# One ring of four PSUM banks for the maxima and the work of the change of halves

### Which function is being tuned?

```python
def _ln(x, g, b):
    m = jnp.mean(x, axis=-1, keepdims=True)
    v = jnp.mean(jnp.square(x - m), axis=-1, keepdims=True)
    return (x - m) * jax.lax.rsqrt(v + EPS) * g + b

def _attn(x, ctx, wq, wk, wv, wo, bo, heads):
    ...
    sim = jnp.einsum('bhid,bhjd->bhij', q, k) * scale
    a = jax.nn.softmax(sim, axis=-1)
    out = jnp.einsum('bhij,bhjd->bhid', a, v)
    out = out.transpose(0, 2, 1, 3).reshape(b, n, heads * dh)
    return out @ wo + bo
...
h1 = _ln(x, n1_g, n1_b)
x = _attn(h1, h1, q1, k1, v1, o1_w, o1_b, heads) + x
h2 = _ln(x, n2_g, n2_b)
x = _attn(h2, context, q2, k2, v2, o2_w, o2_b, heads) + x
h3 = _ln(x, n3_g, n3_b)
proj = h3 @ ff_w1 + ff_b1
a, g = jnp.split(proj, 2, axis=-1)
ff = a * jax.nn.gelu(g, approximate=False) @ ff_w2 + ff_b2
return ff + x
```

### Which lines change?

Bank DB joins the ring, which now has four banks, and every step of the change of halves of the first three phases (both turns back to features, both projections, the features) takes the next bank of the ring, where the turns back, the first projection and the first two features took DB. A step waits for the reader of the turn four places before it. The first user of DB in the ring waits for the first values. One bank of values at the start moves from DB to OB, and the memset of OB that VectorE did is gone. The last phase keeps DB and OB.

```diff
@@ -48,6 +48,7 @@
 ROWS = STACK + 1
 ST, SM, OB, DB = 0, 3, 6, 7
 RING = 3
+TURN_BANKS = (SM, SM + 1, SM + 2, DB)
 ACC = (ST, OB)
 FB, FRING = 2, 4
 STORED = 2
@@ -386,31 +387,45 @@
                 turns.append(("maxima", maxima_group(i)))
             for q, at in ways(i, pair):
                 turns += [("turn", NG * q + g) for g in range(STORED, NG) if at == PE_AT[f"turn {g}"] and q < 3]
-                turns += [("project", q)] * (at == PE_AT["project 1"] and q < 3)
-                turns += [("features", 1 + q)] * (at == PE_AT["features 2"] and q < 3)
+                turns += [("by feature", q, c) for c in (1, 2) if at == PE_AT[f"by feature {c}"] and q < 3]
+                turns += [("project", q, t) for t in range(HT) if at == PE_AT[f"project {t}"] and q < 3]
+                turns += [("features 01", 1 + q)] * (at == PE_AT["features 01"] and q < 3)
+                turns += [("features 2", 1 + q)] * (at == PE_AT["features 2"] and q < 3)
                 turns += [("tile", f"q{q}{w}") for w in "ABC" if at == PE_AT["tile " + w] and q < 2]
     turn_of = {t: n for n, t in enumerate(turns)}
 
     def turn_bank(*turn):
-        return SM + turn_of[turn] % RING
-
-    def turn_wait(*turn):
-
-        n = turn_of[turn] - RING
-        if n < 0:
-            return None
-        kind, k, *qt = turns[n]
+        return TURN_BANKS[turn_of[turn] % len(TURN_BANKS)]
+
+    def turn_done(n):
+
+        kind, k, *rest = turns[n]
         if kind == "smax":
-            return smax_used, 2 * k + qt[0] + 1
+            return smax_used, 2 * k + rest[0] + 1
         if kind == "maxima":
             return mt_evac, k + 1
         if kind == "turn":
             return tok_scaled, scaled_value(k)
+        if kind == "by feature":
+            return on_split[rest[0]], k + 1
         if kind == "project":
-            return res_done, HT * (k + 1)
-        if kind == "features":
+            return res_done, HT * k + rest[0] + 1
+        if kind == "features 01":
+            return whole_ready, h_value(k, 1)
+        if kind == "features 2":
             return whole_ready, h_value(k, DC - 1)
         return sq_lo, TILES.index(k) + 1
+
+    def turn_wait(*turn):
+
+        n = turn_of[turn] - len(TURN_BANKS)
+        if n >= 0:
+            return turn_done(n)
+        return (v_evac, 1) if turn_bank(*turn) == DB else None
+
+    def last_turn_in_db():
+
+        return turn_done(max(n for n in range(len(turns)) if TURN_BANKS[n % len(TURN_BANKS)] == DB))
 
     def scores_bank(i, pair):
         return ST + (2 * i + pair) % RING
@@ -424,8 +439,12 @@
         if e == 0:
             return ps[:, (1, 2, OB)[c], :]
         if c < DC - 1:
-            return db_half(c)
-        return ps[:, turn_bank("features", e) if e < 4 else OB, 0:HALF]
+            return ps[:, turn_bank("features 01", e), c * HALF:c * HALF + HALF] if e < 4 else db_half(c)
+        return ps[:, turn_bank("features 2", e) if e < 4 else OB, 0:HALF]
+
+    def by_feature_in(q, c):
+
+        return ps[:, turn_bank("by feature", q, c), 0:HALF] if q < 3 else db_half(c - 1)
 
     def turned_in(G):
 
@@ -440,7 +459,7 @@
 
     def projected_in(q, t):
 
-        return ps[:, DB if t == 0 else turn_bank("project", q) if q < 3 else OB, 0:D]
+        return ps[:, turn_bank("project", q, t) if q < 3 else (DB, OB)[t], 0:D]
 
     def tile_in(t):
 
@@ -459,7 +478,7 @@
         return xn[:, T % HT, :] if e else xn_start[:, T, :]
 
     def values_bank(a, t):
-        return ((DB, OB, 0, 1), (2, DB, 0, 1))[a][t]
+        return ((DB, OB, 0, 1), (2, OB, 0, 1))[a][t]
 
     def wqk_part(engine, c):
         return engine.tensor_tensor(wqk1l[:, c, :], wqk1r[:, c, :], wqk1h[:, c, :], ALU.subtract)
@@ -570,7 +589,7 @@
             if kt == 0:
                 if g == 0 and p % 2 == 0:
                     pe.wait_ge(v_evac, NT * (p // 2) + NT)
-                pe.wait_ge(consts_made, 3)
+                pe.wait_ge(consts_made, 2)
                 if G:
                     pe.wait_ge(o_evac, G)
             pe.wait_ge(exp_done, 2 * (GH * G + GH - 1) + kt // 2 + 1)
@@ -605,7 +624,7 @@
             pe.wait_ge(*free)
             pe.wait_ge(tok_scaled, scaled_value(NG * q + min(2 * c + 1, LAST)))
             for qt in range(HT):
-                ins = nc.tensor.transpose(db_half(c - 1)[:, qt * P:qt * P + P],
+                ins = nc.tensor.transpose(by_feature_in(q, c)[:, qt * P:qt * P + P],
                                           tokens_of(c)[:, qt, :, :, :].rearrange("p k j d -> p (k j d)"), ident[:, :])
             ins.then_inc(by_feature, 1)
             return on_split[c], q + 1
@@ -647,7 +666,7 @@
         f["v3"] = values(0, 3, f["kB"])
         smax(3, 0), smax(3, 1)
         f["w0"] = values(1, 0, f["qkC"])
-        f["w1"] = values(1, 1, f["v0"])
+        f["w1"] = values(1, 1, f["v1"])
         maxima(0)
         smax(4, 0), smax(4, 1)
         f["w2"] = values(1, 2, f["v2"])
@@ -655,7 +674,6 @@
         f["w3"] = values(1, 3, f["v3"])
         smax(6, 0), smax(6, 1)
         pe.wait_ge(v_evac, 2 * NT)
-        free = f["w1"]
 
         def pair_of(r, f, sides=(1, 0)):
 
@@ -679,29 +697,27 @@
                             products(part(wah, cols), part(wal, cols), part(h1, toks), part(h2, toks), DC),
                             False).then_inc(ag_ready, 1)
 
-        def next_half(q, at, free):
+        def next_half(q, at):
 
             for g in range(STORED, NG):
                 if at == PE_AT[f"turn {g}"] and q < 3:
                     turn(NG * q + g, turn_wait("turn", NG * q + g))
             for c in (1, 2):
                 if at == PE_AT[f"by feature {c}"]:
-                    free = turn_back(q, c, free)
-            if at == PE_AT["project 0"]:
-                free = project(q, 0, free)
-            if at == PE_AT["project 1"]:
-                project(q, 1, turn_wait("project", q))
+                    turn_back(q, c, turn_wait("by feature", q, c))
+            for t in range(HT):
+                if at == PE_AT[f"project {t}"]:
+                    project(q, t, turn_wait("project", q, t))
             if at == PE_AT["features 01"]:
-                transposes(1 + q, 0, free)
-                free = transposes(1 + q, 1, None)
+                transposes(1 + q, 0, turn_wait("features 01", 1 + q))
+                transposes(1 + q, 1, None)
             if at == PE_AT["features 2"]:
-                transposes(1 + q, 2, turn_wait("features", 1 + q))
+                transposes(1 + q, 2, turn_wait("features 2", 1 + q))
             tiles = [f"q{q}{w}" for w in "ABC" if at == PE_AT["tile " + w] and q < 2]
             for t in tiles:
                 tile_start(t)
             for t in tiles:
                 tile_end(t)
-            return free
 
         for i in range(SLOTS):
             for pair in range(2):
@@ -715,7 +731,7 @@
                 if pair == MAXIMA_AT and maxima_group(i):
                     maxima(maxima_group(i))
                 for q, at in ways(i, pair):
-                    free = next_half(q, at, free)
+                    next_half(q, at)
                 if (i, pair) in FF_FIRST_AT:
                     k = FF_FIRST_AT.index((i, pair))
                     pair_of(0, k // 2, (1 - k % 2,))
@@ -739,6 +755,7 @@
                 if f == MC - 1:
                     ins.then_inc(acc_ready, 1)
 
+        free = last_turn_in_db()
         for n in range(2 * MC):
             if n < MC:
                 pair_of(0, n, {0: (), 1: (0,)}.get(n, (1, 0)))
@@ -833,7 +850,7 @@
             act.wait_ge(*((by_feature, 2 * q + c) if c else (on_scaled, q + 1)))
             if q:
                 act.wait_ge(oproj_ready, HT * q)
-            nc.scalar.activation(onh[:, c, :], db_half(c - 1) if c else ot[:, :],
+            nc.scalar.activation(onh[:, c, :], by_feature_in(q, c) if c else ot[:, :],
                                  ACT.Copy).then_inc(on_rounded[c], 1)
 
         def wa_part(k):
@@ -1019,10 +1036,10 @@
 
             dve.wait_ge(on_rounded[c], q + 1)
             if c == LAST // 2:
-                nc.vector.tensor_tensor(onh[R64:P, c, :], db_half(c - 1)[R64:P, :], onh[R64:P, c, :],
+                nc.vector.tensor_tensor(onh[R64:P, c, :], by_feature_in(q, c)[R64:P, :], onh[R64:P, c, :],
                                         ALU.subtract).then_inc(on_split[c], 1)
             else:
-                nc.vector.tensor_tensor(onl[:, c, :], db_half(c - 1), onh[:, c, :], ALU.subtract).then_inc(on_split[c], 1)
+                nc.vector.tensor_tensor(onl[:, c, :], by_feature_in(q, c), onh[:, c, :], ALU.subtract).then_inc(on_split[c], 1)
 
         def residual(q, t):
             T = HT * (q % 2) + t
@@ -1061,8 +1078,6 @@
         tile("qkC")
         for i in range(1, AHEAD):
             smax(i, 0), smax(i, 1)
-        dve.wait_ge(v_evac, 2)
-        nc.vector.memset(ps[:, OB, 0:HALF], 0.0).then_inc(consts_made, 1)
         dve.wait_ge(stacked["kA"][1], 16 * 3)
```

### What does the profiler show before the change?

How to read it: one execution, slowest core, us unless ns; L and a number is a source line. 1 busy time by engine, 2 the same in 40 slices (tenths; PEclk the granted TensorE clock), 3 DMA queues, 4 the chain that set the end, 5 groups by cost and what they waited for, 6 DMA issues and landing times.

```text
span 283.4 us, 6573 instructions; the slowest of 8 cores (279.5 to 283.4 us)
## 1 busy us (share of the span) xinstructions
PE 247.4 (87%) x1895; PEld 177.3 (63%) x1895; DVE 175.2 (62%) x330; ACT 163.0 (58%) x310; POOL 88.9 (31%) x103
## 2 busy tenths in 40 slices
PE   0199998999999888999988889998799699999995
PEld 0177775655556565445656445465466499999994
DVE  6874568687778963777696376689930337542121
ACT  8464225788876557546676843669953555323321
POOL 7547500303130236011025921104710236743232
PEclk9999999599999999989799996899956999999999
DMA  6999905000101204300002406332250000010001
GB/s 168 281 354 309 338 1 112 3 20 23 45 22 19 97 23 143 113 19 3 2 22 68 112 1 231 93 95 70 89 154 0 2 0 2 2 46 2 2 1 46
DMA packets 12697, 22.21 MB, mean 78 GB/s; under 512 B 3656, under 2 KB 7192, under 8 KB 12664
## 3 DMA queue, kind: packets, MB, share of 16 engines
q1 hardware_dynamic: 11848, 19.57, 22.3%
q0 software_dynamic: 816, 2.23, 2.4%
HBM read 12.08 MB, written 1.74 MB: 49 GB/s over the span
## 4 chain that ended last, share of the span: by engine, by line
PE 74%; DVE 9%; issue 7%; ACT 5%; DMA 3%; DVEq 0%; ACTq 0%; POOL 0%; SPq 0%; POOLq 0%
PE ps L321 23%; PE ps L547 16%; PE ps L579 15%; PE ps L560 9%; PE ps L737 6%; DVE nm L993 3%; DMA craw<-ctx_t 3%; PE ps L592 2%; ACT pr L812 2%; DVE mv L949 1%; PE ps L600 1%; DVE xs L1032 1%; PE ps L496 1%; PE ps L608 1%; DVE h L973 1%
## 5 line engine op out<-in xcount | busy, mean ns | idle before, releaser
L993 DVE TENSOR_REDUCE nm<-ps 128x1 f32<-128x512 f32 x160 | 102.3, 683 | 36.3 <-PE ps L547 35.4
L812 ACT ACTIVATE pr<-ps 128x512 f32<-128x512 f32 x160 | 87.5, 601 | 31.7 <-PE ps L560 29.9
L547 PE MATMUL ps<-ks,qs 63*128 63x512 f32 x160 | 68.9, 479 | 8.0 <-DVE nm L993 5.2
L560 PE MATMUL ps<-qs,ks 64*128 64x256 f32 x320 | 70.1, 330 | 3.4 <-ACT pr L812 3.2
L560 PEld LDWEIGHTS ps<-qs,ks 64*128 64x128 f32 x320 | 47.5, 201 | 10.7 <-issue 9.7
L547 PEld LDWEIGHTS ps<-ks,qs 63*128 63x128 f32 x160 | 29.2, 193 | 34.8 <-issue 34.2
L579 PE MATMUL ps<-pr,v 128*17 128x256 f32 x640 | 48.1, 424 | 0.0
L321 PE MATMUL ps<-h,wah 128*128 128x256 f32 x200 | 38.2, 286 | 0.0
L321 PEld LDWEIGHTS ps<-h,wah 128*128 128x128 f32 x200 | 31.1, 193 | 1.2 <-issue 1.1
L579 PEld LDWEIGHTS ps<-pr,v 128*17 128x17 f32 x640 | 15.8, 102 | 16.0 <-issue 4.9
L910 ACT ACTIVATE gate<-ps,small_sb 128x256 f32<-128x256 f32 x20 | 9.4, 474 | 28.5 <-PE ps L321 28.5
(11 more groups left out here) (127 smaller groups left out, 344.4 us busy)
## 6 DMA issues: line engine op xcount, KB each, us to landing
war<-wa SPq DMA_DIRECT2D x6, 640.0 KB, 4.2
wbr<-wb SPq DMA_DIRECT2D x2, 800.0 KB, 4.9
outs<-onraw SPq DMA_DIRECT2D x8, 128.0 KB, 2.0
qs<-sq POOLq DMA_DIRECT2D x8, 128.0 KB, 2.2
wqk1r<-wqk SPq DMA_DIRECT2D x3, 320.0 KB, 9.3
qs<-sq SPq DMA_DIRECT2D x7, 128.0 KB, 2.3
ks<-sq_v SPq DMA_DIRECT2D x3, 256.0 KB, 5.1
ks<-sq_pr SPq DMA_DIRECT2D x3, 256.0 KB, 3.2
```

The source lines that it names most:

```text
L547: nc.tensor.matmul(ps[:, turn_bank("smax", i, qt), :], qs[rows_of(h, STACK), h // 2, toks], keys_of(p)[0][rows_of(h, STACK), h // 2, :], s ...
L560: ins = nc.tensor.matmul(ps[:, scores_bank(i, pair), (kt % 2) * HALF:(kt % 2) * HALF + HALF], keys_of(p)[0][rows_of(h, ROWS), h // 2, kt * ...
L812: nc.scalar.activation(pr_pairs[pair][:, i % ring, :, :].rearrange("p k n -> p (k n)"), ps[:, scores_bank(i, pair), :], ACT.Exp, scale=SCA ...
L993: nc.vector.tensor_reduce(nm[:, G % 2, qt, row:row + 1], ps[:, turn_bank("smax", i, qt), :], AX_X, ALU.max, negate=True).then_inc(smax_use ...
```

### How long did it take before?

| | before |
|---|---|
| median of 3 runs | 293.12 us (286.17 to 294.32) |
| the profiled execution's own time | 285.11 us |
| its span, slowest core | 283.4 us |
| spans of the 8 cores | 279.5 to 283.4 us |
| TensorE busy | 247.4 us (87%) |
| TensorE weight load busy | 177.3 us (63%) |
| VectorE busy | 175.2 us (62%) |
| ScalarE busy | 163.0 us (58%) |
| share of the chain of waits | PE 74%; DVE 9%; issue 7%; ACT 5%; DMA 3% |

### Did it help?

Run time went down by 3.1%.

| | before | after |
|---|---|---|
| median (lowest to highest), 5 runs each, same chip | 286.17 us (283.36 to 294.32) | 276.85 us (273.49 to 286.17) |
| ratio to before, 95% interval | | 0.9686 [0.9625, 0.9748] |
| the profiled execution's own time | 285.11 us | 273.49 us |
| spans of its 8 cores | 279.5 to 283.4 us | 266.5 to 271.8 us |
| mean granted clock of its cores | 0.946 to 0.957 | 0.962 to 0.987 |

What follows compares the result with a forecast made beforehand. TensorE was taken to bound the kernel between about 45 and 205 us. Gains of 1.6 and about 2 us, less some 0.5 us returning as waits, made about 3 us (1.0%): 289.8 us, range 281.5 to 293.5.

Steps and rivals of the forecast that it cites:

- TensorE bounds the kernel where the change acts: Between about 45 and 205 us TensorE is nearly full, for example busy 22.79 of 24.00 us.
- its waits for VectorE: Three kinds of TensorE wait, 5.2, 1.6 and 0.7 us, together 7.5 us and on the path.
- the 5.2 and 0.7 us of waits for reductions: Maxima matmuls (9 times) and tiles (2 times) wait for VectorE's reductions to free a bank; about 2 us would go.
- The discount: Only about 2 us counted, since one more bank hides bursts, not stretches where VectorE is behind for long (180 to 205).
- The upper bound: The listed TensorE waits for VectorE that the banks can touch, 7.5 us; about 3 us was forecast to be gained.
- In the change of halves the longer ring is largely spent on its own steps: The ring there also carries four more turns, three times, so the gain in distance is largely spent.
- The wait for the split goes: The second turn back to features waits for the split of the first, 1.6 us (3 times); should go.
- The memset that goes is off the path: Dropping the memset of a bank was taken to be off the path; no time was counted for it.
- The other side: Maxima matmuls wait behind projections or features, about 1 us net per change, twice over: 299 us; over 2% slower had 0.07.
- The level: The forecast time of 289.8 us, set against times before of 286.17 to 294.32 around 293.12.
- the terms of the sum (1.6, 2, less 0.5): Split wait 1.6 us, reduction waits about 2, less some 0.5 returning as waits for exponentials: about 3 us, 1.0%.

### Why was the prediction wrong?

The main cause of the 3.1% is the distance in the ring, the banks that TensorE fills in turn and VectorE or ScalarE empties. With four banks in place of three TensorE waits for the reader four turns back. The stretches of the run are named below by ScalarE's 160 exponentials, 40 for each phase; the three changes of halves lie in 40 to 60, 80 to 100 and 120 to 140. At full clock the same work took 0.9 us less of 15.6 in exponentials 20 to 40, without a change of halves, and 0.6 less of 21.4 in the first change. At nearly equal clocks a core's span fell by about 7.1 us (278.7 to 271.6). The rest, some 2.4 of 9.5 us, came with a higher mean clock (0.958 to 0.971). Putting all work on three banks made the kernel 3.2% slower than before. With four banks in use, a wait of the maxima matmuls for the reader three turns back, in exponentials 60 to 80 alone, took back 1.0 of the 1.25 us won there; the same in 20 to 40 took back 0.45 of 0.9, and what makes the other half is open.

- *TensorE bounds the kernel where the change acts, and its waits for VectorE are what can be won.* Right. The waits named (of a maxima matmul for a reduction, of a turn back for the split, for a tile's bank) are gone from the trace of after.
- *Of the 5.2 and 0.7 us of waits for reductions, some 2 us go, since VectorE is behind for long where it is busy 22.97 of 25.00 us.* This is the step that failed: its size. The stretches without a change of halves give 0.9 us (exponentials 20 to 40), 1.25 (60 to 80, cores at full clock, 23.56 to 22.31) and 1.3 (100 to 120), and the first 1.2 (0 to 20, from 18.1 us to 16.9 on the one core of after that also had 6.8 us at clock 0.50), of which some 0.3 is the memset: over 4 us for the ring. The discount was read from one stretch of the profile, 180 to 205 us, and held at one place in it: after the last change of halves a wait of 1.09 us for a reduction stayed as 1.09 us of another instruction, and exponentials 140 to the last took 17.3 us in both. Elsewhere VectorE was less full (18.54 of 24.00 us, 15.28 of 24.00), and with one reduction (682 ns) more in the queue no maxima matmul of the slowest core had a listed wait for it. The gain was largest where VectorE was busy 61 to 64% of the stretch (1.3 us) and least, for the length, where it was 85% (0.6 us in the first change).
- *The upper bound: the listed waits, 7.5 us.* It was taken as a ceiling of which less than half would come. That the whole gain at equal clock, 7.1 us, lies near it is luck: by stretches at full clock on one core, 0.66 us listed gave 0.88, 1.29 gave 0.64, 0.75 gave 1.32 and 1.09 gave nothing. TensorE's busy time fell too, by 0.60 us of the 0.88. Two waits of maxima matmuls for a tile's reader, 0.6 us in all, stood in no term of the forecast and went as well. And other waits grew: those for exponentials from 3.0 to 5.5 us, those for the last reduction ahead of a transposition from 1.1 to 3.0. Both were forecast to stay, with 0.5 us for the first. The sum of the list fell by 1.3 us while the time fell by 9.
- *In the change of halves the longer ring is largely spent on its own steps.* Half right. With the fourth bank in the ring only there, the first change took 20.8 us in place of 21.4, so it gained 0.6. Less than the other stretches for its length, but not nothing; in the changed kernel the first change gained 0.6 us, and the other two, between cores with about as much time at clock 0.50, some 1.0 (24.2 to 23.1) and 0.8 (23.0 to 22.2).
- *The wait for the split goes.* Right: 1.6 us, three times, became 0.6 us, three times, for the scaled tokens.
- *The clock.* The forecast had no term for it. Before, exponentials 0 to 20, 80 to 100 and 120 to 140 show a granted clock of 0.50 for 6.8, 4.8 and 5.5 us on the mean of the cores; after, 2.1, 0.4 and 2.0. In return the last stretch of heads has 6.0 in place of 2.6. The number of banks bears on it. In exponentials 0 to 20 all eight cores of each of the three profiled kernels with a ring of three banks there (before, three banks for everything, the fourth only inside the changes) were at 0.50 for 6.8 us; in the four with four banks there and no memset it was 1.7 to 2.6 us on the mean, and two to five cores had it at all. By which waits it does so is not shown: with waits put back ahead of the second change five cores of eight fell in it, with the memset put back, and no such wait, four of eight. The Trainium skill, page "TensorE: Matmul & The Clock Gate", section "A second HAM failure mode: psum-queue depth-cycling", says that cycling through PSUM banks can leave TensorE idling in small pieces often enough that its clock goes down and up. The trace of before agrees in kind: it fell to 0.50 for 6.8 us in a stretch where TensorE was busy 16.09 of 17.98 us.
- *The memset that goes is off the path.* Not quite: with it back its stretch took some 0.3 us more on cores with as much time at clock 0.50. Whether it also lowers the clock is open; the ratio with it was 0.9738 [0.9677, 0.9798] against 0.9686 [0.9625, 0.9748].
- *The other side: a maxima matmul four turns behind a projection or features waits longer.* It did not come at four banks, where no maxima matmul of the slowest core has a listed wait for a bank. With three banks for everything maxima matmuls of the slowest core waited 1.7 us for the split and 1.0 us for the whole features, and the first change of halves took 23.3 us in place of 21.4.
- *The level.* 289.8 us, with a range down to 281.5, leaned on a median of 293.12 us from three runs; the terms of the sum (1.6, 2, less 0.5) give 290.0 from there. With two more runs the median of before was 286.17 us, and beside the experiments 285.14 and 283.24, so part of the miss in microseconds is this. The forecast ratio, 0.99, missed too.

### What carries over to other kernels?

Where the engine that bounds a kernel hands buffers to a bursty reader, do not write off most of its waits for that reader because the reader is busy. Here one more bank won some 7 us at equal clock, with the reader busy 61 to 85% of the stretches that gained, and nothing in the last stretch, where the wait only moved to another instruction. Ask stretch by stretch what the engine will wait for next; one stretch does not speak for the others. This is one kernel: how far it carries was not tried. The Trainium skill, page "Perfetto Trace Analysis", section "Optimization Strategy", reads a gap that keeps repeating on the engine that should be full as a possible shortage of buffers; here it was one, but the list of gaps told neither its size nor the share of each stretch (0.66 us listed gave 0.88, 1.09 gave nothing). Compare stretches of equal work, cut at an instruction that every trace holds, and compare them at equal granted clock before a gain is put down to anything.

### What was not expected of the hardware?

At the same clock and for the same instructions, TensorE's busy time itself shrank when it waited less: 14.62 to 14.02 us in exponentials 20 to 40, 19.61 to 19.07 in 100 to 120. The profile models the ends of matmuls, so this may be its way of counting; no run tells the two apart.

The granted clock went to 0.50 in a stretch (exponentials 0 to 20 of before) where TensorE was busy 16.09 of 17.98 us and no single listed wait in it was longer than 1.1 us. The length of that wait does not decide it: after, the same instruction waits 1.2 us at the same place on all eight cores, and on four of them the clock stayed at 1.00. Its falls kept to the same work on nearly all cores of one kernel, eight of eight in exponentials 80 to 100 of before. The kernel with the fourth bank inside the changes alone gained some 1.5 us at equal clock, lost as much through a clock of 0.950 in place of 0.957, and ended at a ratio of 1.0001.
